# Hypergraph loop of a graph network on one core: other turns for the convolution, the output's products, the turning back and the last preparation steps

### What is the reference?

```python
h = x @ W                                        # (8, 1024, 64)
alpha = softmax(where(H.T > 0, leaky_relu(h @ a_node), NEG))      # edges x nodes
agg = alpha @ h                                  # one row for each of 64 hyperedges
beta = sigmoid((h @ a_gn)[:, None, :] + (agg @ a_ge)[:, :, None])
all_he = elu(beta[..., None] * h[:, None] + (1 - beta[..., None]) * agg[:, :, None])
industry = (adj / deg) @ (x @ W_ind)             # the convolution
coefs1 = softmax(where(H > 0, attn_scores(elu(agg)), NEG))
g = einsum('bne,benf->bnf', coefs1, all_he)
coefs2 = softmax(attn_scores(stack([industry, g])))   # attn_scores(f) = tanh(f @ fcW + fcb) @ av
x = layernorm(x + coefs2[0] * industry + coefs2[1] * g)
```

### What was edited?

Convolution, per pair: before, 16 steps in turns 0 to 18, some turns with two steps, both halves in bank `ps_b`. After, one step a turn, the first half in turns 0 to 10 in `ps_b`, the second in turns 36 to 47 in `ps_a`. The output's hidden products and differences move from even turns to odd ones but for one; the products of turning back are issued in four pieces at turns 48, 49, 53 and 55, where there were two at 51 and 55. The preparation's last steps (coefficients turned, gates, rows for the convolution) come four turns later on TensorE, ScalarE and GpSimd. The logits and the rows of h get tiles of their own. The matching steps of ScalarE, VectorE and GpSimd move along.

```diff
-        logits = z_pair[:, 0:2, :].rearrange("p a n -> p (a n)")
-        h_rows = z_pair[:, 2:4, :].rearrange("p a (t n) -> p (a t) n", n=P)
+        logits = sb("h_logits", [P, N])
+        h_rows = sb("h_h_rows", [P, NT, P])
...
+        def convolved(h):
+
+            return (ps_b, ps_a)[h]
 
...
-                    if i == 46 or i == 48:
-                        h = (i - 46) // 2
+                    if i == 50 or i == 52:
+                        h = (i - 50) // 2
                         if h == 0:
                             pe.wait_ge(e["h_hT_copied"], 2 * (s + 1))
+                            if s >= 1:
+                                pe.wait_ge(e["h_ind_copied"], 2 * s)
                             pe.wait_ge(e["h_c_ready"], s + 1)
                         else:
                             pe.wait_ge(e["h_c_copied"], 2 * s + 1)
...
-                CONVOLVED = {0: 1, 2: 1, 3: 2, 4: 1, 6: 1, 7: 2, 11: 2, 12: 1, 14: 1, 15: 2, 16: 1, 18: 1}
+                CONVOLVED = (0, 1, 2, 5, 6, 7, 9, 10, 36, 38, 40, 42, 44, 45, 46, 47)
 
                 def convolve_at(p, i):
 
-                    first = sum(n for at, n in CONVOLVED.items() if at < i)
-                    for step in range(first, first + CONVOLVED.get(i, 0)):
-                        h, t = divmod(step, NT)
-                        if step == 0:
+                    if i in CONVOLVED:
+                        h, t = divmod(CONVOLVED.index(i), NT)
+                        if h == 0 and t == 0:
                             pe.wait_ge(e["h_irows_copied"], 2 * (p + 1))
                             if p >= 2:
                                 pe.wait_ge(e["h_y_ready"], 2 * (p - 1))
-                        if step == NT:
-                            pe.wait_ge(e["h_ind_copied"], 2 * p + 1)
-                        mm = nc.tensor.matmul(ps_b[:, :], ind_rows[:, t, :], adjT[:, t, half_cols(h)], start=(t == 0), stop=(t == NT - 1))
+                        if h == 1 and t == 0 and p < LAST:
+                            pe.wait_ge(e["h_hT_copied"], 2 * (p + 2))
+                        mm = nc.tensor.matmul(convolved(h)[:, :], ind_rows[:, t, :], adjT[:, t, half_cols(h)], start=(t == 0), stop=(t == NT - 1))
                         if t == NT - 1:
                             mm.then_inc(e["h_ind_ready"], 1)
 
...
                     if first + count == 4:
                         mm.then_inc(e["h_d_ready"], 1)
 
-                def turn_back(r, h):
-
-                    for t in range(NT // 2):
+                def turn_back(r, h, first, count):
+
+                    for t in range(first, first + count):
                         at = (h * NT // 2 + t) * P
                         nc.tensor.matmul(post_bank(r, h)[:, t * P:(t + 1) * P], outT[:, at:at + P], perm_half[:, :], start=True, stop=False)
                         mm = nc.tensor.matmul(post_bank(r, h)[:, t * P:(t + 1) * P], indT[r % 2][:, at:at + P], perm[:, :], start=False, stop=True)
-                    mm.then_inc(e["h_oT_ready"], 1)
-
-                DIFFERENCES = {30: (0, 0, 1), 31: (0, 1, 2), 32: (0, 3, 1), 44: (1, 0, 1), 45: (1, 1, 2), 46: (1, 3, 1)}
+                    if first + count == NT // 2:
+                        mm.then_inc(e["h_oT_ready"], 1)
+
+                HIDDEN = (13, 15, 17, 19, 29, 31, 33, 35)
+                DIFFERENCES = (21, 23, 24, 25, 37, 39, 41, 43)
+                TURNED_BACK = (48, 49, 53, 55)
 
                 def post_at(r, i):
 
-                    if 22 <= i <= 28 and i % 2 == 0:
-                        j = (i - 22) // 2
+                    if i in HIDDEN:
+                        n = HIDDEN.index(i)
+                        h, j = divmod(n, 4)
+                        if n == 0:
+                            pe.wait_ge(e["h_ind_copied"], 2 * (r + 1) + 1)
+                            pe.wait_ge(e["h_g_ready"], r + 1)
+                        elif n == 4:
+                            pe.wait_ge(e["h_blended"], 2 * r + 1)
+                        else:
+                            pe.wait_ge(e["h_zp_tanh"], 8 * r + n)
+                        hidden(r, h, j)
+                    if i in DIFFERENCES:
+                        h, j = divmod(DIFFERENCES.index(i), 4)
                         if j == 0:
-                            pe.wait_ge(e["h_ind_copied"], 2 * (r + 2))
-                            pe.wait_ge(e["h_g_ready"], r + 1)
-                        else:
-                            pe.wait_ge(e["h_zp_tanh"], 8 * r + j)
-                        hidden(r, 0, j)
-                    if 36 <= i <= 42 and i % 2 == 0:
-                        j = (i - 36) // 2
-                        pe.wait_ge(*((e["h_blended"], 2 * r + 1) if j == 0 else (e["h_zp_tanh"], 8 * r + 4 + j)))
-                        hidden(r, 1, j)
-                    if i in DIFFERENCES:
-                        h, first, count = DIFFERENCES[i]
-                        if first == 0:
                             pe.wait_ge(e["h_zp_tanh"], 8 * r + 4 * (h + 1))
-                        difference(r, h, first, count)
-                    if i == 51:
-                        pe.wait_ge(e["h_blended"], 2 * (r + 1))
-                        turn_back(r, 0)
-                    if i == 55:
-                        pe.wait_ge(e["h_y_ready"], 2 * r + 1)
-                        turn_back(r, 1)
+                        difference(r, h, j, 1)
+                    if i in TURNED_BACK:
+                        h, part = divmod(TURNED_BACK.index(i), 2)
+                        if part == 0:
+                            pe.wait_ge(*((e["h_y_ready"], 2 * r + 1) if h else (e["h_blended"], 2 * (r + 1))))
+                        turn_back(r, h, 2 * part, 2)
 
...
-                    if i == 7 or i == 17:
-                        h = (i - 7) // 10
+                    if i == 9 or i == 46:
+                        h = i // 46
                         dve.wait_ge(e["h_ind_ready"], 2 * p + h + 1)
                         if p == 0 and h == 0:
                             dve.wait_ge(e["h_deg_used"], 1)
-                        nc.vector.tensor_tensor(indT[p % 2][:, half_cols(h)], ps_b[:, :], inv_degree[:, half_cols(h)], ALU.mult).then_inc(e["h_ind_copied"], 1)
+                        nc.vector.tensor_tensor(indT[p % 2][:, half_cols(h)], convolved(h)[:, :], inv_degree[:, half_cols(h)], ALU.mult).then_inc(e["h_ind_copied"], 1)
 
...
-                    if i == 32 or i == 46:
-                        blend(r, (i - 32) // 14)
-                    if i == 49:
+                    if i == 25 or i == 44:
+                        blend(r, (i - 25) // 19)
+                    if i == 48:
                         add_x(r, 0)
-                    if i == 53:
+                    if i == 54:
                         add_x(r, 1)
-                    if i == 54:
+                    if i == 55:
                         means(r)
-                    if i == 60:
+                    if i == 61:
                         variances(r)
 
```

More of the change, by code:

```diff
@@ L294, in setup_at @@
                         nc.gpsimd.tensor_tensor(rows, rows, inv2[:, :].unsqueeze(2).broadcast_to([P, 2 * NT, EDGES]), ALU.mult).then_inc(e["h_c_ready"], 1)
-                    if i == 52:
+                    if i == 56:
                         pool.wait_ge(e["h_gate_tanh"], 2 * (s + 1))
@@ L306, in post_at @@
                         nc.gpsimd.tensor_tensor(outT[:, :], gT[:, :], indT[r % 2][:, :], ALU.subtract).then_inc(e["h_gap_ready"], 1)
-                    if i == 54 and r < LAST:
+                    if i == 55 and r < LAST:
                         pool.wait_ge(e["h_mean_ready"], r + 1)
                         nc.gpsimd.tensor_tensor(y, y, mean[:, :].unsqueeze(2).broadcast_to([P, 2 * NT, C]), ALU.subtract).then_inc(e["h_centred"], 1)
-                    if i == 60:
+                    if i == 61:
                         pool.wait_ge(e["h_var_ready"], r + 1)
@@ L314, in post_at @@
                         nc.gpsimd.tensor_tensor(rstd[:, :], var[:, :], minus_half[:, :], ALU.pow).then_inc(e["h_rstd_ready"], 1)
-                    if i == 61 and r < LAST:
+                    if i == 62 and r < LAST:
                         pool.wait_ge(e["h_rstd_ready"], r + 1)
@@ L436, in setup_at @@
                         mm.then_inc(e["h_cT_ready"], 1)
-                    if i == 50:
+                    if i == 54:
                         pe.wait_ge(e["h_gatee_ready"], s + 1)
@@ L440, in setup_at @@
                         nc.tensor.matmul(own_bank(s, 0)[:, :], spread2[:, 1, :], xT[:, half_cols(0)], start=True, stop=True).then_inc(e["h_gate_ready"], 1)
-                    if i == 52:
+                    if i == 56:
                         pe.wait_ge(e["h_gate_tanh"], 2 * s + 1)
                         nc.tensor.matmul(own_bank(s, 1)[:, :], spread2[:, 1, :], xT[:, half_cols(1)], start=True, stop=True).then_inc(e["h_gate_ready"], 1)
-                    if i == 54:
+                    if i == 58:
                         if s >= 1:
@@ L447, in setup_at @@
```

(28 more changed lines are left out.)

### What does the profiler show before the change?

The page is one execution under the profiler, slowest core; times in us unless marked ns, Lnnn a source line. Parts: engine busy times, 40 slices in busy tenths (PEclk is TensorE's granted clock), DMA queues, the critical chain, the costliest instruction groups (busy, mean ns, idle before and its releaser), DMA issues. The chain is left out here.

```text
span 3129.5 us, 66729 instructions
## 1 busy us (share of the span) xinstructions
PE 2721.4 (87%) x27839; PEld 1208.7 (39%) x27839; DVE 2423.5 (77%) x2730; ACT 1996.2 (64%) x2747; POOL 1861.3 (59%) x1413
## 2 busy tenths in 40 slices
PE   5878878878639999999999999999999759599997
PEld 3212222211114444444444444444444347374443
DVE  5898988889639889898899989899899511331998
ACT  3788888878527787887878878788788511120110
POOL 1688887888616677777776777767767523300000
PEclk7999999999869999999999999999999979789999
DMA  4000000000040020020200202002010130410000
GB/s 132 7 1 7 1 14 1 8 7 8 14 104 2 2 36 2 2 39 2 39 2 2 39 2 39 2 2 39 2 22 2 22 91 1 100 24 0 4 10 14
DMA packets 178838, 66.37 MB, mean 21 GB/s; under 512 B 164962, under 2 KB 174434, under 8 KB 178530
## 3 DMA queue, kind: packets, MB, share of 16 engines
q1 hardware_dynamic: 176946, 61.83, 9.7%
q10 hardware_dynamic: 1584, 0.20, 0.0%
HBM read 47.33 MB, written 14.68 MB: 20 GB/s over the span
## 5 line engine op out<-in xcount | busy, mean ns | idle before, releaser
L1501 DVE CUSTOM_DVE_ANT_0 g_tile<-g_ps_s,g_fence 128x1024 f32<-128x1024 f32 x576 | 705.2, 1225 | 165.3 <-PE g_ps_s L1198 105.1
L1513 DVE STREAM_TRANSPOSE g_turned<-g_tile 128x1024 f32<-128x1024 f32 x576 | 714.5, 1241 | 13.7 <-POOL g_tile L1461 12.5
L1461 POOL TENSOR_TENSOR g_tile<-g_tile,g_row_inv 128x1024 f32<-128x1024 f32 x360 | 681.7, 1894 | 28.3
L1328 ACT ACTIVATE g_tile<-g_tile,g_least 128x1024 f32<-128x1024 f32 x576 | 656.8, 1142 | 38.5 <-DVE g_least L1501 38.3
L333 POOL TENSOR_TENSOR h_weighted<-h_elu,h_coef 128x1024 f32<-128x1024 f32 x256 | 605.5, 2370 | 116.6 <-DVE h_elu L942 104.1
L1455 POOL TENSOR_TENSOR g_row_inv<-g_row_sum,g_minus_one 128x1 f32<-128x1 f32 x576 | 317.1, 554 | 467.2 <-ACT g_tile L1328 466.9
L1198 PE MATMUL g_ps_s<-g_x_fold,g_query 64*128 64x512 f32 x2048 | 578.7, 644 | 18.2 <-DVE g_least L1501 17.0
L1229 PE MATMUL g_ps_m<-g_turned,g_x_value 32*64 32x256 f32 x16384 | 524.4, 383 | 0.0
L1229 PEld LDWEIGHTS g_ps_m<-g_turned,g_x_value 32*64 32x64 f32 x16384 | 335.2, 131 | 286.2 <-issue 225.8
L546 PE MATMUL h_ps_c<-h_hT,h_pick 64*64 64x512 f32 x2048 | 287.0, 631 | 155.0 <-DVE h_shifted L917 154.7
L917 DVE SCALAR_TENSOR_TENSOR h_shifted<-h_ps_c,h_agg,h_beta 128x1024 f32<-128x1024 f32 x256 | 327.4, 1279 | 53.4 <-PE h_ps_c L546 45.8
(11 more groups left out here) (343 smaller groups left out, 3186.7 us busy)
## 6 DMA issues: line engine op xcount, KB each, us to landing
g_x_value<-x SPq DMA_DIRECT2D x32, 256.0 KB, 6.2
g_h_value<-g_hidden SPq DMA_DIRECT2D x32, 256.0 KB, 5.5
h_weighted<-in_adj SPq DMA_DIRECT2D x8, 512.0 KB, 10.8
adjT<-h_adjT SPq DMA_DIRECT2D x8, 512.0 KB, 6.0
g_graph<-in_adj SPq DMA_DIRECT2D x1, 4096.0 KB
c_adjT<-adjT SPq DMA_DIRECT2D x1, 4096.0 KB, 14.4
k_adjT<-adjT SPq DMA_DIRECT2D x1, 4096.0 KB
h_x_rows<-in_x SPq DMA_DIRECT2D x10, 256.0 KB, 3.8
```

The costliest lines, as they stand in the source:

```text
L1328: nc.scalar.activation(tile[k][:, :], tile[k][:, :], ACT.Exp, bias=least[k][:, :], scale=-1.0, accum_out=row_sum[k][:, :]).then_inc(e["g_p ...
L1461: nc.gpsimd.tensor_tensor(tile[k][:, :], tile[k][:, :], row_inv[k][:, :].broadcast_to([P, N]), ALU.mult).then_inc(e["g_scaled_pool"], 1)
L1501: nc.vector.tensor_tensor_reduce(out=tile[k][:, :], in0=ps_s[n % 2][:, :], in1=fence[:, i, :], scale=1.0, scalar=-LOWEST, op0=ALU.add, op1 ...
L1513: nc.vector.transpose(turned[index(u) % 2][:, :, i, :], tile[n % SLOTS][:, :].rearrange("p (m n) -> p m n", n=ROWS)).then_inc(e["g_turned" ...
```

### How fast was the old version?

| | before |
|---|---|
| time, median of 3 (lowest to highest) | 3126.76 us (3122.89 to 3130.12) |
| profiled execution: its time, its span | 3131.33 us, 3129.5 us |
| TensorE matmul busy | 2721.4 us, 87% |
| VectorE busy | 2423.5 us, 77% |
| ScalarE busy | 1996.2 us, 64% |
| GpSimd busy | 1861.3 us, 59% |
| shift (line 917), 256 times, from 84.6 to 832.9 us | 327.4 us, 1279 ns each |
| elu (line 942), 256 times | 312.6 us, 1221 ns each |
| weighting on GpSimd (line 333), 256 times | 605.5 us, 2370 ns each |

### What was expected?

VectorE was taken to pace the hypergraph loop, standing only for late TensorE spread products. Pair gains of 5, 2.8, 2.8 and 0 us sum to 10.6 us; less 2 us for GpSimd, the forecast was 3118 us, range 3106 to 3131 us.

### What happened to the run time?

About level: a run takes 0.30% less time than it did.

The changed kernel takes 3117.33 us (median of 9 runs, 3113.37 to 3122.58), where the kernel before took 3126.76 us (9 runs, 3122.89 to 3131.0) beside it: a ratio of 0.9970 with a 95% interval of 0.9960 to 0.9981, so 9.4 us or 0.3% faster. The profiled execution has a span of 3114.7 us, against 3129.5 us; the latter is one of the longer executions of the kernel before (3131.33 us, 4.6 us above its median), so the two profiles lie further apart than the medians.

What follows compares the result with a forecast made beforehand.

Steps and rivals of the forecast that it cites:

- pair, forecast: Gain per pair of the hypergraph loop: first pair 5 us, second and third 2.8 us each, last nothing.
- What bounds the loop: Hypergraph loop: VectorE's shift and elu set the pace, about 2.5 us a turn; it stands only when TensorE's spread product is late.
- The price of one extra product on an odd turn: TensorE has 0.42 us to spare in a plain odd turn; one more 512-column product, about 1 us, overruns by about 0.55 us.
- The convolution's gain of 5 us a pair: Convolution's overruns per pair fall from about 8.5 us to about 3.5 us, with six single steps left on odd turns.
- The output on odd turns: Output's products beside the sums: some 15 overruns of 0.6 us, three hidden by VectorE's work; 7.3 us, before about 4 us.
- Turning back, 3.2 to 2.1 us a pair: Products of turning back late in a pair, issued in halves: cost 2.1 us where it was 3.2 us.
- The 2 us taken off for GpSimd: Taken off the summed gain: the preparation's last steps meet GpSimd's centring of y closely, with little to spare; 2 us.
- The way to the other side: Odd-turn products cost 0.9 us, not 0.6 us, through clock or tanh; three pairs of 15 lose 14 us, time 3130 us.

### Why was the prediction right, and where a step of it missed?

**The main cause.** The kernel became 9.4 us faster (3126.76 to 3117.33 us) because TensorE's extra products no longer pile up in single turns of the hypergraph loop: the convolution's steps stand one to a turn and none beside the node scores, and turning back is issued in four pieces instead of two. With the convolution in single steps and nothing else changed, the kernel took 3116.26 us; with turning back in four pieces and nothing else 3121.74 us; with both 3107.05 us. That is 19 us below the kernel before, so the other parts of the change gave about 10 us back.

**The forecast of 3118 us** came within 1 us, but its sum, 10.6 us minus 2 us, was made of terms that missed in both directions, so that it came so close is luck. In the table a gain is positive. The measured terms are differences of the waits that VectorE's timeline lists, from one execution of each kernel. For the output they are those behind its hidden and difference products and its blending, for the convolution the others of turns 0 to 19 and, after, those of turns 44 to 46, for turning back those of turns 47 to 55; a small rest makes up the pair's sum.

| us | first pair | second | third | last |
|---|---|---|---|---|
| convolution, forecast | 5 | 5 | 5 | |
| convolution, measured | 3.2 | 5.4 | 5.9 | 2.7 |
| output's products, forecast | 0 | -3.3 | -3.3 | |
| output's products, measured | 0 | -4.5 | -2.9 | -5.0 |
| turning back, forecast | 0 | 1.1 | 1.1 | |
| turning back, measured | 0.2 | 2.3 | 2.3 | 3.7 |
| pair, forecast | 5 | 2.8 | 2.8 | 0 |
| pair's waits, measured | 3.9 | 3.2 | 5.4 | 0.5 |

**What bounds the loop: right in the main.** The forecast had VectorE set the pace, standing only where TensorE is late with the next spread product. In the changed kernel VectorE's listed waits in the loop sum to 58.0 us where they were 71.3 us, and the loop shrank by 12.1 us, its busy time unchanged. "Only" was too strong: of the 71.3 us TensorE ended 54.4 us, ScalarE 10.9 us and GpSimd 6.0 us. The Trainium skill, "TensorE: Matmul & The Clock Gate", section "Step-by-step: what each phase is for", says that matmuls stay in program order while only weight loads are pulled ahead. The trace agrees: the spread product at 287.70 us came directly behind the convolution step at 286.64 us.

**The price of one extra product on an odd turn: right.** About 0.55 to 0.6 us was forecast; the waits read 0.64 to 0.66 us for a plain turn and 0.46 us where the turn had more slack. The last pair shows it in its purest form, a hidden or difference product on nearly every odd turn from 13 to 43. VectorE's timeline of the kernel after:

```profile
686.07 1.28 DVE L924 SCALAR_TENSOR_TENSOR h_shifted<-h_ps_c,h_agg,h_beta 128x1024 f32<-128x1024 f32 x1 [0.64 <-PE h_ps_c L552]
...
691.64 1.28 DVE L924 SCALAR_TENSOR_TENSOR h_shifted<-h_ps_c,h_agg,h_beta 128x1024 f32<-128x1024 f32 x1 [0.64 <-PE h_ps_c L552]
...
697.21 1.28 DVE L924 SCALAR_TENSOR_TENSOR h_shifted<-h_ps_c,h_agg,h_beta 128x1024 f32<-128x1024 f32 x1 [0.64 <-PE h_ps_c L552]
```

**The convolution's gain of 5 us a pair: right on the mean of the first three pairs, wrong by pair.** In the first pair, which has no output beside it, the waits of turns 0 to 19 fell from 6.67 to 2.33 us, and turns 44 and 46 added 1.10 us: 3.2 us, because the waits before were 6.7 us there and not 8.5 us. The forecast had six single steps left on odd turns. So few aren't needed: with all sixteen single steps inside turns 0 to 18, nine of them on odd turns, the waits of turns 0 to 19 fell by 11.7 us in all. The room that TensorE has in a turn explains it. In an odd turn, which also has the sums, it stood 0.42 us, in an even turn of the last pair 1.41 us (TensorE's timeline of the kernel after):

```profile
692.98 1.09 PE L552 MATMUL h_ps_c<-h_hT,h_pick 64*64 64x512 f32 x8 [1.41 <-DVE h_shifted L924]
```

A step of about 1 us fits into an even turn, but not beside the node scores, which take 1.9 us and cost about 0.5 us by themselves: before, turn 4 had both, and VectorE waited 1.38 us. And a turn's room is larger where VectorE has work beside shift and elu. With single steps alone, those at turns 5 and 7 of the second pair showed no wait and that at turn 11 0.35 us; a second step there overruns. In a plain odd turn two steps cost about as much as two such turns with one step each (1.3 us, and 0.64 to 0.66 us each), so by these rows doubling isn't dear by itself: it is dear where it leaves room in another turn unused. This working is read from the traces; no kernel moved the step beside the node scores alone.

**The output on odd turns, a loss of 3.3 us a pair for the second and third pair, and nothing for the last in sum: about right, by the sum.** Waits in turns 20 to 46 rose from 4.2 us to 7.7, 6.1 and 7.5 us in the last three pairs. About 0.65 us of each is a step of the convolution, and the hidden products at turns 13 to 19 cost 1.7, 1.7 and 2.4 us besides, so the loss is 4.5, 2.9 and 5.0 us. The last pair took 182.6 us where it took 182.4 us. What wasn't seen is that the move doesn't pay: with the output's products back on even turns and turning back whole, the kernel took 3121.20 us, and with them on odd turns 3125.11 us. By the medians, moving the output's products costs 3.9 us, and the convolution's second half, the later preparation and the later layer norm together cost 4.9 us (3121.20 us against 3116.26 us), but no kernel separated them clear of the intervals. In the profiles the loop of the changed kernel is 7.2 us longer than that of the kernel with single steps and pieces alone (736.2 and 729.0 us), and the last pair accounts for as much (182.6 and 175.4 us). It has no preparation beside it, so there the later preparation isn't the cause.

**Turning back, 3.2 to 2.1 us a pair: right in kind, mis-sized by half.** The waits of turns 47 to 55 went from 3.4 to 1.1 us in the second and third pair, since only the pieces at turns 53 and 55 still cost a listed wait (0.44 and 0.68 us) and those at 48 and 49 none, and from 6.5 to 2.7 us in the last, for which the forecast had no term of its own. Most of the last figure is not the pieces' doing: with single steps alone, and turning back whole as before, the waits there were 3.4 us. In the profiled execution of the kernel before, spread products there took 1.70 and 1.92 us for 1.09 us. Put back whole in the changed kernel, turning back made it 3125.11 us: 7.8 us where three pairs at 1.1 us make 3.3 us, with intervals that just touch.

**The 2 us taken off for GpSimd: not there.** VectorE's waits on GpSimd around the three changes of pair went from 4.4 to 5.0 us only. What meets the layer norm closely is ScalarE: in turn 60 it now copies rows for the next convolution (0.58 us) and squares y (1.04 us), and VectorE waited 1.09 us for it in the second and third pair. But the waits of turns 56 to 63 stayed at 1.4 us there, as others went, and all of VectorE's waits on ScalarE fell from 10.9 to 7.6 us. VectorE's timeline of the second pair:

```profile
444.31 1.22 DVE L949 SCALAR_TENSOR_TENSOR h_elu<-h_ps_e,h_reluv 128x1024 f32<-128x1024 f32 x1 [1.09 <-ACT h_ps_e L747]
```

Another new wait on ScalarE is in turn 14. In the third pair ScalarE has the exponential of the logits and a hidden tanh one after the other (1.14 us and 0.67 us),

```profile
491.38 1.14 ACT L663 ACTIVATE h_logits<-h_logits,h_neg_max 128x1024 f32<-128x1024 f32 x1
...
492.51 0.67 ACT L701 ACTIVATE h_z_pair<-h_ps_b,h_fcb 128x512 f32<-128x512 f32 x1
```

and VectorE's elu then waited 0.88 us for ScalarE's exponential:

```profile
495.36 1.23 DVE L949 SCALAR_TENSOR_TENSOR h_elu<-h_ps_e,h_reluv 128x1024 f32<-128x1024 f32 x1 [0.88 <-ACT h_ps_e L747]
```

In the first pair, which has no hidden tanh, it waited 0.79 us at the same place:

```profile
126.31 1.23 DVE L949 SCALAR_TENSOR_TENSOR h_elu<-h_ps_e,h_reluv 128x1024 f32<-128x1024 f32 x1 [0.79 <-ACT h_ps_e L747]
```

So the tanh adds 0.09 us, and the rest is the exponential, which before cost 0.16 us, as VectorE was already late by its waits for TensorE.

**The way to the other side, 0.9 us a product through clock or tanh: not met as a price of every product.** The waits of plain odd turns stayed at 0.64 us, and a tanh added 0.09 us where it met the exponential of the logits. The clock did fall, but in single places: three of the output's waits in the second and third pair were 1.34, 1.91 and 2.05 us with the granted clock at 0.50 to 0.61.

### What carries over to other kernels?

Where one engine paces a loop and another has a little room in every turn, the room of each turn can be used once, and what is left of it is lost: spread extra work in short pieces, first over the turns with the most room or with extra work of the pacing engine, and put no second piece where one already overruns. Here that was worth 11 us for the convolution and 4 to 9 us for turning back. When a change moves several things to new turns, time each alone, since this one held 19 us of gain and about 10 us of loss.

### What did the runs show of the hardware?

TensorE's clock can fall within the loop, after it has stood for VectorE, and one shift then waits 1.1 to 1.6 us longer. In the kernel after, the joining for the edges and the blending share turn 25 of the loop. VectorE's timeline in the third pair:

```profile
529.32 1.42 DVE L847 SCALAR_TENSOR_TENSOR h_he<-h_below,h_above 128x64 f32<-128x64 f32 x1
530.66 0.68 DVE L879 SCALAR_TENSOR_TENSOR h_outT<-h_ps_b,h_outT 128x512 f32<-128x512 f32 x1
...
539.54 1.28 DVE L924 SCALAR_TENSOR_TENSOR h_shifted<-h_ps_c,h_agg,h_beta 128x1024 f32<-128x1024 f32 x1 [2.05 <-PE h_ps_c L552]
```

TensorE's timeline for the same stretch: it stood 3.17 us, and then its products took longer (1.93 us for the sums instead of 1.07 us). In the second pair the same happened.

```profile
529.46 1.09 PE L552 MATMUL h_ps_c<-h_hT,h_pick 64*64 64x512 f32 x8 [0.42 <-DVE h_shifted L924]
533.72 1.31 PE L552 MATMUL h_ps_c<-h_hT,h_pick 64*64 64x512 f32 x8 [3.17 <-DVE h_shifted L924]
534.96 1.93 PE L563 MATMUL h_ps_g<-h_weighted,h_collect 128*32 128x512 f32 x8
536.82 1.63 PE L494 MATMUL h_ps_b<-h_indT,h_fcW_quads 128*128 128x512 f32 x2
```

The busy times by stretch (PE, PEld, DVE, ACT and POOL busy, the granted clock, DMA share, GB/s) show the granted clock at 0.61 and 0.53 there, and 1.00 before and behind:

```profile
530.00:532.00 2.00, 0.54 (x8) 0.00 (x0) 2.00 (x3) 1.14 (x2) 0.65 (x1) 1.00 0.00 0
532.00:534.00 2.00, 0.28 (x4) 0.21 (x8) 1.91 (x3) 1.42 (x2) 1.45 (x1) 1.00 0.00 0
534.00:536.00 2.00, 2.00 (x16) 0.20 (x8) 1.91 (x2) 1.83 (x2) 1.85 (x2) 0.61 0.00 0
536.00:538.00 2.00, 2.00 (x10) 0.50 (x2) 1.49 (x2) 1.74 (x3) 1.86 (x2) 0.53 0.00 0
538.00:540.00 2.00, 1.94 (x13) 0.61 (x12) 0.46 (x1) 1.25 (x2) 1.92 (x1) 1.00 0.00 0
```

The shift that followed waited 2.05 us, where the others behind one product waited 0.65 us. A granted clock near 0.5 is the lower of the two levels, 1.2 GHz for 2.4 GHz. The Trainium skill, "TensorE: Matmul & The Clock Gate", section "What's actually happening", says that the gate passes either half of the pulses or all of them, by how busy the array has been; the 0.53 agrees, and the 0.61 is a mean over a stretch in which it changed. The kernel before has such falls too, after other turns (a wait of 1.97 us where the second pair's turn 12 is shifted, with the granted clock at 0.63 and 0.52), and the runs didn't isolate what they cost in all.

The length of the stand alone doesn't tell where the clock falls. In turn 34 of the second pair TensorE stood 1.50 us in the kernel after and in the one with the first half of the convolution doubled again, with the same instructions around it. In the kernel after the granted clock then read 0.50 and 0.70, the sums took 1.93 us, and the shift waited 1.91 us; in the other the sums took 1.06 us and the shift waited 0.32 us. The kernels with single steps alone and with single steps and pieces run the same program in the first pair, and there 4 and 8 spread products took over 1.4 us instead of 1.09 us; the pair took 176.8 and 180.2 us. So where the clock falls differs from one execution to the next, and with it some 3 us of a pair.
